# Four seams of an attention and feed-forward kernel: a later wait for three vectors, another order of loads and gates between two batches, rows ahead of constants at the start, half rows at the end

## The diff under test

Four places are edited. (1) VectorE waits for bo, gamma and beta in `second_norm` of a batch's first block and no longer before the block's sums. (2) Between the batches SyncE issues row tiles 4 to 11 of batch 1 after down chunks 12, 13, 15, 16, 18, 19, 21 and 22 and no longer after each of 11 to 18, and two raw weights after 19 and 21 and no longer after 13 and 14; ScalarE takes the four banks in the order 2, 3, 0, 1, and TensorE waits for the first two of them before it writes ps_j and for all four only before its first `values`. (3) At the start the first two row tiles are issued ahead of the five constants, ScalarE does one `Ln` before its first real one, and the waits for constants move to their first users. (4) The last block's gates, products, sums and stores go by halves of rows (512 columns) with a second buffer for the gate and for the input rows, which is loaded ahead, and a one-column Silu stands ahead of the wait for the last product.

```diff
--- before.py
+++ after.py
@@ -391,6 +391,10 @@
     GAM = f32(63488, 1024)
     XR = f32(65536, 1024)
     BO = f32(67584, 1024)
+
+    GT2 = f32(57344, 1024)
+    XR2 = f32(59392, 1024)
+    LAST = B_PER_CORE * NBLK - 1
     psd = [pso, pss, psj[0], psj[1]]
     sets = [pb[0:4], psd]
 
@@ -436,9 +440,10 @@
                 sp.nop().then_inc(fence, 1)
                 sp.wait_ge(fence, NENG * (f + 1))
 
-            for dst, src in ((idf_s, idf_in), (tri_s, tri_in),
-                             (blk_s, blk_in), (cneg_s, cneg_in), (bcols, bqkv_in)):
-                sp.dma_start(out=dst[:, :], in_=src[:, :]).then_inc(ld_const, 16)
+            def constants():
+                for dst, src in ((idf_s, idf_in), (tri_s, tri_in),
+                                 (blk_s, blk_in), (cneg_s, cneg_in), (bcols, bqkv_in)):
+                    sp.dma_start(out=dst[:, :], in_=src[:, :]).then_inc(ld_const, 16)
 
             def raw(b, n):
                 if n > 1:
@@ -494,6 +499,8 @@
                 if b == 0:
                     for tt in range(16):
                         rows(b, tt)
+                        if tt == 1:
+                            constants()
                         if tt in (1, 2, 6, 7):
                             raw(b, (1, 2, 6, 7).index(tt))
                     for n in range(4, 6):
@@ -612,24 +619,31 @@
                     for hc in range(RING, NHC):
                         down(N + 1, hc)
                         if blk == NQB - 1 and b == 0:
-                            if 11 <= hc < 19:
-                                rows(1, hc - 7)
-                            if hc in (13, 14):
-                                raw(1, hc - 11)
+
+                            if hc in (12, 13, 15, 16, 18, 19, 21, 22):
+                                rows(1, 4 + (12, 13, 15, 16, 18, 19, 21, 22).index(hc))
+                            if hc in (19, 21):
+                                raw(1, hc // 2 - 7)
                 N = b * NBLK + NBLK - 1
                 if b == 0:
                     for tt in range(12, 15):
                         rows(1, tt)
-                store(b, N, 0)
-                residual(b, N, 1)
-                if b == 0:
+                    store(b, N, 0)
+                    residual(b, N, 1)
                     rows(1, 15)
-                store(b, N, 1)
-                if b == 0:
+                    store(b, N, 1)
                     for n in range(4, 6):
                         raw(1, n)
+
+            sp.wait_ge(t_o, (LAST + 1) * 4)
+            sp.dma_start(out=XR2[:, :], in_=x_rows(x_in, B_PER_CORE - 1, 15)).then_inc(ld_xr, 16)
+            for m in range(4):
+                i, cols = m // 2, slice((m % 2) * 512, (m % 2 + 1) * 512)
+                sp.wait_ge(v_out, LAST * 2 + m + 1)
+                sp.dma_start(out=A(y_out, (B_PER_CORE * T - 256 + i * 128) * D + (m % 2) * 512, [[D, 128], [1, 512]]),
+                             in_=S[i][:, cols]).then_inc(st_y[i], 16)
             for i in range(2):
-                sp.wait_ge(st_y[i], 16 * NBLK * B_PER_CORE)
+                sp.wait_ge(st_y[i], 16 * NBLK * B_PER_CORE + 16)
             end(0)
 
         @block.gpsimd
@@ -815,7 +829,7 @@
                     turned(b, tt)
                     if b > 0 and tt == 8:
 
-                        pe.wait_ge(a_sg, NBLK * 4)
+                        pe.wait_ge(a_sg, NBLK * 4 - 2)
                     n = tt - AFTER_TILE[b]
                     if n >= 0:
                         for key, half in SLOT0[2 * n:2 * n + 2]:
@@ -829,6 +843,9 @@
                         scores(b, g)
                     for key, half in pieces_at(g):
                         piece(b, key, half)
+                    if g == 1 and b > 0:
+
+                        pe.wait_ge(a_sg, NBLK * 4)
                     if g > 0:
                         values(b, g - 1)
 
@@ -998,26 +1015,31 @@
                     if tt in at:
                         prep(b, at.index(tt))
                     if b > 0 and tt == 9:
-                        for m in range(4):
+                        for m in (2, 3, 0, 1):
                             gates(NBLK * b - 1, m)
+                    if b == 0 and tt == AFTER_TILE[b] + 3:
+                        act.wait_ge(ld_const, 80)
                     if tt > AFTER_TILE[b] + 2:
                         evac(b, SLOT0_DONE[tt - AFTER_TILE[b] - 3])
 
             def gates(N, m):
                 act.wait_ge(t_dn, (N + 1) * NHC)
-                if m % 2 == 0 and N * 2 + m // 2 > 0:
-                    act.wait_ge(v_sg, N * 2 + m // 2)
+
+                turn = m // 2 if N != NBLK - 1 else 1 - m // 2
+                if m % 2 == 0 and N * 2 + turn > 0:
+                    act.wait_ge(v_sg, N * 2 + turn)
                 if m == 0 and N % NBLK == 0:
 
                     act.wait_ge(v_ol, (N // NBLK + 1) * NQE)
                 act.activation(GT[:, (m % 2) * 512:(m % 2 + 1) * 512], psd[m][:, 0:512], AF.Silu,
                                scale=1.0 / 127.0).then_inc(a_sg, 1)
 
-            act.wait_ge(ld_const, 80)
+
+            act.wait_ge(v_eps, 1)
+            act.activation(ln_s[:, 15:16], eps_s[:, 0:1], AF.Ln)
             for b in range(B_PER_CORE):
 
                 if b == 0:
-                    act.wait_ge(v_eps, 1)
                     normalise(0)
 
                 for key in SLOT0_DONE[15 - AFTER_TILE[b]:]:
@@ -1139,9 +1161,13 @@
                     root(N + 1)
                 if b == 0:
                     normalise(1)
-                else:
-                    for m in range(4):
-                        gates(NBLK * B_PER_CORE - 1, m)
+
+            act.activation(ln_s[:, 0:1], eps_s[:, 0:1], AF.Silu)
+            act.wait_ge(t_dn, (LAST + 1) * NHC)
+            act.wait_ge(v_sg, LAST * 2)
+            for m in range(4):
+                act.activation((GT, GT2)[m // 2][:, (m % 2) * 512:(m % 2 + 1) * 512], psd[m][:, 0:512], AF.Silu,
+                               scale=1.0 / 127.0).then_inc(a_sg, 1)
             end(0)
 
         @block.vector
@@ -1221,10 +1247,12 @@
                     at = (4, 5, 7, 8)
                     if tt in at:
                         prep(b, at.index(tt))
+                    if b == 0 and tt == AFTER_TILE[b] + 3:
+                        ve.wait_ge(ld_const, 80)
                     if tt > AFTER_TILE[b] + 2:
                         low(b, SLOT0_DONE[tt - AFTER_TILE[b] - 3])
                     if b > 0 and tt in (9, 10):
-                        gated(NBLK * b - 1, tt - 9)
+                        gated(NBLK * b - 1, 10 - tt)
                     if b > 0 and tt in (11, 13):
                         output(NBLK * b - 1, tt // 13)
                     if tt > 13:
@@ -1274,18 +1302,17 @@
 
             def gated(N, i):
                 k = N * 2 + i
-                ve.wait_ge(a_sg, N * 4 + i * 2 + 2)
+                ve.wait_ge(a_sg, N * 4 + (i if N != NBLK - 1 else 1 - i) * 2 + 2)
                 ve.wait_ge(v_s, k + 1)
                 ve.tensor_mul(S[i][:, :], S[i][:, :], GT[:, :]).then_inc(v_sg, 1)
 
             def output(N, i):
                 k = N * 2 + i
-                ve.wait_ge(v_sg, k + 1)
+                ve.wait_ge(v_sg, k + 1 if N != NBLK - 1 else N * 2 + 2)
                 ve.wait_ge(ld_xr, 16 * (k + 1))
                 ve.tensor_add(S[i][:, :], S[i][:, :], XR[:, :]).then_inc(v_out, 1)
 
             ve.memset(eps_s[:, :], 1e-5).then_inc(v_eps, 1)
-            ve.wait_ge(ld_const, 80)
             for b in range(B_PER_CORE):
 
                 if b == 0:
@@ -1392,6 +1419,8 @@
                                   hb[:, :, 0, cols]).then_inc(v_hlo, 1)
 
                 def second_norm(N):
+                    if N % NBLK == 0:
+                        ve.wait_ge(ld_vec, 48 * (N // NBLK + 1))
                     for m in range(4):
                         i = m // 2
                         cols = slice((m % 2) * 512, (m % 2 + 1) * 512)
@@ -1418,7 +1447,6 @@
                         ve.wait_ge(v_yg, k + 1)
                         ve.tensor_add(S[i][:, :], S[i][:, :], BET[:, :]).then_inc(v_s, 1)
 
-                ve.wait_ge(ld_vec, 48 * (b + 1))
                 ve.wait_ge(st_x, 16 * 3 * (b + 1))
                 for blk in range(NQB):
                     N = b * NBLK + blk * 2
@@ -1455,10 +1483,15 @@
                     second_norm(N + 1)
                 if b == 0:
                     normalise(1)
-                else:
-                    for i in range(2):
-                        gated(NBLK * B_PER_CORE - 1, i)
-                        output(NBLK * B_PER_CORE - 1, i)
+
+            ve.wait_ge(v_s, LAST * 2 + 2)
+            ve.wait_ge(ld_xr, 16 * (LAST * 2 + 2))
+            for m in range(4):
+                i, cols = m // 2, slice((m % 2) * 512, (m % 2 + 1) * 512)
+                ve.wait_ge(a_sg, LAST * 4 + m + 1)
+                ve.tensor_mul(S[i][:, cols], S[i][:, cols], (GT, GT2)[i][:, cols]).then_inc(v_sg, 1)
+                ve.wait_ge(v_sg, LAST * 2 + m + 1)
```

(1 more changed line is left out.)

## The computation

```python
xn = layernorm(x)                                # x: 16 x 2048 x 1024, f32
q, k, v = split_heads(xn @ Wq + bq), ...         # 16 heads of 64
o = softmax(causal(q k^T / 8)) v
s = layernorm(o @ Wo + bo) * gamma + beta
h = silu(xn @ wg^T) * (xn @ wu^T)                # int weights / 127, hidden 3072
x = x + s * silu(h @ wd^T)
```

## The kernel as it stood

| | |
|---|---|
| time, median of 3 runs | 4479.78 us (4477.03 to 5229.04) |
| the profiled execution: its own time / span of its slowest core | 4499.54 / 4497.9 us |
| spans of the eight cores | 4469.3 to 4497.9 us |
| TensorE matmul busy | 4253.9 us, 95% of the span |
| VectorE, ScalarE busy | 62%, 33% |
| chain that ended last | PE 82%, issue 6%, DVE 6%, ACT 5%, DMA 1% |
| TensorE busy and granted clock, 0 to 60 us | 36.30 of 60 us, 1.00 |
| the same, 1130 to 1165 us (attention to first block, batch 0) | 22.12 of 35 us, 0.79 |
| the same, 3370 to 3410 us (the same place, batch 1) | 23.84 of 40 us, 0.83 |
| the same, 2250 to 2300 us (end of batch 0) | 36.07 of 50 us, 0.91 and 0.89 |
| the same, 4470 to 4498 us (end) | 10.61 of 28 us, 0.78 |

### Its profile

The page is one execution under the profiler, slowest core; times in us unless marked ns, Lnnn a source line. Parts: engine busy times, 40 slices in busy tenths (PEclk is TensorE's granted clock), DMA queues, the critical chain, the costliest instruction groups (busy, mean ns, idle before and its releaser), DMA issues.

```text
span 4497.9 us, 88842 instructions; the slowest of 8 cores (4469.3 to 4497.9 us)
## 1 busy us (share of the span) xinstructions
PE 4253.9 (95%) x32192; PEld 2536.4 (56%) x32192; DVE 2768.5 (62%) x4393; ACT 1503.2 (33%) x2076; POOL 499.4 (11%) x700
## 2 busy tenths in 40 slices
PE   7999999996899999999989999999968999999998
PEld 5444444442775857758454444444427668485673
DVE  6677767777554664646456666676675646465462
ACT  5444445546211211112244444445462112021120
POOL 0355555553000000000000000000000000000000
PEclk9999999999889999999999999999999999999999
DMA  5333333333454645545441010010025645455544
GB/s 161 88 71 80 71 73 85 63 69 98 136 169 136 191 145 152 178 136 165 150 150 52 27 32 25 27 36 18 20 76 162 188 139 170 144 175 160 147 125 133
DMA packets 255374, 497.81 MB, mean 111 GB/s; under 512 B 31842, under 2 KB 77156, under 8 KB 252004
## 3 DMA queue, kind: packets, MB, share of 16 engines
q1 hardware_dynamic: 231140, 448.07, 33.0%
q0 software_dynamic: 23808, 44.06, 5.4%
HBM read 418.61 MB, written 81.79 MB: 111 GB/s over the span
## 4 chain that ended last, share of the span: by engine, by line
PE 82%; issue 6%; DVE 6%; ACT 5%; DMA 1%; SPq 0%; DVEq 0%; ACTq 0%
PE ps_sc L886 13%; PE ps_j L698 13%; PE ps_sc L906 7%; PE ps_j L923 7%; PE ps_j L886 7%; PE ps_o L780 6%; PE ps_j L709 6%; PE ps_sc L753 6%; PE ps_s L923 4%; PE ps_o L923 4%; PE ps_s L886 3%; PE ps_o L886 3%; DVE arena_r L1344 3%; PE ps_s L790 2%; ACT arena_r L1052 2%
## 5 line engine op out<-in xcount | busy, mean ns | idle before, releaser
L1052 ACT ACTIVATE arena_r<-ps_sc,negm_s 128x1024 f32<-128x1024 f32 (+2 forms) x640 | 601.0, 984 | 921.1 <-PE ps_sc L753 851.6
L698 PE MATMUL ps_j<-arena_x,arena_r 128*128 128x512 bf16 x3072 | 701.1, 381 | 24.5 <-DVE arena_r L1173 18.4
L1344 DVE TENSOR_TENSOR arena_r<-arena_r 128x1024 bf16<-128x1024 f32 (+2 forms) x640 | 674.1, 1091 | 5.7 <-DVE arena_r L1338 0.5
L1338 DVE CAST arena_r<-arena_r 128x1024 bf16<-128x1024 f32 (+2 forms) x616 | 384.2, 626 | 440.9 <-ACT arena_r L1052 402.6
L698 PEld LDWEIGHTS ps_j<-arena_x,arena_r 128*128 128x128 bf16 x3072 | 286.3, 98 | 402.5 <-issue 85.0
L780 PE MATMUL ps_o<-arena_r 128*64 128x512 bf16 (+3 forms) x3840 | 421.4, 355 | 62.1 <-DVE arena_r L1344 54.3
L753 PE MATMUL ps_sc<-arena_r 64*128 64x512 bf16 (+3 forms) x3840 | 411.8, 348 | 12.6 <-ACT arena_r L1052 12.6
L886 PE MATMUL ps_sc<-arena_r 128*128 128x256 bf16 x3072 | 407.3, 277 | 2.6 <-ACT arena_r L1087 2.6
L1379 DVE TENSOR_TENSOR arena_r<-arena_r,ps_sc 128x256 f32<-128x256 f32 x672 | 281.4, 419 | 188.5 <-PE ps_sc L886 163.6
L709 PE MATMUL ps_j<-arena_r,arena_x 128*128 128x256 bf16 x3072 | 356.2, 274 | 43.4 <-DVE mx_s L1183 24.3
L923 PE MATMUL ps_j<-arena_r,arena_x 128*128 128x512 bf16 x1536 | 396.0, 380 | 0.0
(11 more groups left out here) (110 smaller groups left out, 5096.2 us busy)
## 6 DMA issues: line engine op xcount, KB each, us to landing
arena_r<-scr_gu SPq DMA_DIRECT2D x672, 256.0 KB, 3.4
arena_r<-scr_wd SPq DMA_DIRECT2D x384, 256.0 KB, 2.7
arena_r<-x SPq DMA_DIRECT2D x64, 512.0 KB, 4.3
arena_r<-sums SPq DMA_DIRECT2D x256, 64.0 KB, 2.0
scr_o<-arena_r SPq DMA_DIRECT2D x128, 128.0 KB, 1.9
arena_r<-scr_o SPq DMA_DIRECT2D x32, 512.0 KB, 5.2
y<-arena_r SPq DMA_DIRECT2D x32, 512.0 KB, 2.9
scr_x<-arena_x SPq DMA_DIRECT2D x6, 2048.0 KB, 10.3
```

The costliest lines, as they stand in the source:

```text
L698: ins = pe.matmul(bank[:, 0:512], w[kind][:, dc * 128:(dc + 1) * 128], xn(hl, dc, i * 512, 512), start=m == 0, stop=m == 23)
L1052: act.activation(PF32[h][:, 512 - n0:512 + n1], psc[:, h * 1024 + 512 - n0:h * 1024 + 512 + n1], AF.Exp, bias=negm_s[:, (u % 2) * 2 + h:(u ...
L1338: ve.tensor_copy(PH[G % 2][h][:, part], PF32[h][:, part]).then_inc(v_cast, 1)
L1344: ve.tensor_sub(PL[G % 2][h][:, part], PF32[h][:, part], PH[G % 2][h][:, part]).then_inc(v_ph, 1)
```

## A guess before measuring

TensorE, busy 95% of the span, was the bound, so only its standstills and slow clock could be won: about 20, 14, 3 and 5 us, together 42; 4480 less 42 is 4438, predicted 4439 us, range 4424 to 4460.

## Measured

Change in run time: -0.79%.

The kernel became faster by less than one per cent: the ratio of times after to before is 0.9921, with a 95% interval of 0.9897 to 0.9945, which is 35 us of 4477 us (25 to 46 us). The two executions after that are compared took 4441.10 and 4441.53 us, those before 4475 to 4480 us. The plain median of the runs after, 4817 us, can't be used: in most of them the four cores of one die ran at a lower clock, also in the profiled one, so the profile after is read on cores 4 to 7.

What follows compares the result with a forecast made beforehand.

Steps and rivals of the forecast that it cites:

- The vectors: After attention, both batches: VectorE's sums begin about 11 us earlier once the wait for three vectors moves; about 20 us together.
- Its slow clock: After attention: the eight products after each wait took 1.87 us against 1.04 later, so about 1 us more goes.
- The wait for weight chunks behind the vectors: After attention: the vectors still queue ahead of the next weight chunks, costing 1 to 3 us of new waiting per batch.
- Spread row tiles at the seam: Between the batches: spread loads remove nearly all of TensorE's 9.4 us waits for down weights and some 3 us slow clock.
- Gates in the order 2, 3, 0, 1: Between the batches: with banks 2 and 3 first, about 1.7 us remain of TensorE's 4.6 us wait for the gates.
- The start: Kernel start: first rows issued some 2.2 us earlier, 1.28 us table load off the first tile's chain, following tiles follow; about 3 us.
- The end: Kernel end: 3.43 us of waiting for input rows and table load go, halves overlap gate, product and store; about 5 us.
- The way to a slower or unchanged kernel: After attention and seam: transfers limit, loads stay late, extra instructions add 2 us, ending at 4482 us; no separate chance given.

## Review

### Why the prediction was right, and which of its terms were not

The forecast was 4439 us, from a sum of 42 us, and the measured time is 4441 us, 35 us (25 to 46) below the kernel before by the ratio of 0.9921. The mechanism of the largest term was right. That the sum came out so near is in part luck: one term that was too small partly makes up for three that were too large.

The main cause of the gain is VectorE's later wait for bo, gamma and beta. Made alone, it took 27 us (14 to 40) off the kernel; with it put back into the whole change, the gain fell from 35 to 15 us. Before, TensorE stood for 8.8 to 11.7 us in each batch because VectorE waited for vectors that only the norm needs, and then ran its products, eight at a time, in 1.86 to 1.92 us where the same ones take 1.04 us at a granted clock of 1.00.

- **The vectors, about 20 us in both batches: right in kind, some 3 to 6 us too small.** The stretch from the first gate-and-up product to the first output projection shortened by 12.6 and 10.0 us in the whole change, and by 13.4 and 12.2 us with this edit alone. Its slow clock was counted as 1 us per batch; by the starts of the groups, 1.66 to 1.71 us apart and not 0.87, it cost 1.4 to 2.8 us, as it lasted for nearly two to nearly four groups. The wait for weight chunks behind the vectors, counted as 1 to 3 us per batch, was there with 0 to 4.1 us and mostly under 2 us. The Trainium skill ("DMA: Bandwidth & Descriptors", Queues, rings and completion order) says that each DMA engine takes descriptors in ring order; by that rule chunks issued behind the vectors come late, and the trace agrees: on core 7 after, the ten weight chunks (`scr_gu`) issued behind them took 8.8 us (median) from issue to landing, where the median over the kernel is 3.4 us, and TensorE waited 1.57 us for one of them.
- **Spread row tiles at the seam, nearly all of 9.4 us of waits and 3 us of slow clock behind them, some 11 to 12 us: only 6 to 9.** This is the step that failed: nearly all of the waits for down weights did go, but the same edit moved two raw weights from after down chunks 13 and 14 to after 19 and 21, and I did not follow what ScalarE does with them. ScalarE makes the high part of a raw weight between two row tiles. It now stood 8.0 us for two of them on core 7, 5.2 us of it in one piece, the rows behind came late, and TensorE's waits for rows grew from 1.6 to 5.0 us. With the two raw weights issued after chunks 15 and 17 ScalarE's wait was gone, and the stage from the first output projection of batch 0 to its last down product fell from 956.0 to 950.4 us. That is 14.8 us less than the 965.2 us before, and 11 to 12 less than in the two runs that left the seam as it was (961.8 and 962.6 us): with the raw weights in time the edit gives what was forecast for it or more.
- **Gates in the order 2, 3, 0, 1, about 1.7 us left of 4.6: right on the wait, wrong on its worth.** The wait fell to 2.0 us and the gap between the last down product and the first projection from 5.8 to 3.3 us. The projections that follow grew by as much: with the edits of the seam alone both stretches sum to 106.7 us, as before. In them ScalarE and VectorE still turn rows and make low parts in their own order, and TensorE, 2.5 us earlier, waits for them: 3.0 us for VectorE's low parts where it was 1.8, and 2.3 us for rows where it was 0.5. A wait was taken from an engine that then ran into its suppliers. This is read from the waits; no run has the order of the gates by itself.
- **The start, about 3 us: only 0.7.** The first transpose did begin 3.6 us earlier on core 7 (11.72 against 15.29 us), but the third row tile landed only at 14.06 us and VectorE waited 3.41 us for it. I followed the first tile's chain and not the next tiles' loads. The first 60 us move 163 GB/s both before and after; with all four rows ahead of the constants the wait went to the fifth tile and the first projection came at 35.9 us, against 37.5. The start's edit was not run alone; its 0.7 us is a difference of medians, with 37.1 to 40.4 us over the cores before and 35.7 to 37.8 us after.
- **The end, about 5 us: right.** From the last product to the end of the span it was 17.8 us, and 12.8 after. Made alone this edit gave the same 12.8. On core 7 it divides so: the gates start 1.47 us behind the start of the last group of products and not 2.46, the last store is issued about 3.3 us sooner after that, and it lands 0.6 us faster. Of the table load of 1.28 us, 1.0 us left the path. The Trainium skill ("ScalarE: Activation LUTs", What ACT_TABLE_LOAD costs) gives about 1283 ns for the load and 1380 ns for a drain with it; the trace agrees with the first, while before the change the load started 0.13 us after the last products had ended and the gate 0.02 us after the load, so that no such drain shows on this path, and here the measurement decides.
- **The way to a slower or unchanged kernel, transfers that come as late as before whatever their order,** did not come about. Of the waits for down weights at most 1.3 us is left on any core read, and the waits for weight chunks after attention stayed at 4.1 us or less, where a wait of 8.8 to 11.7 us had been.

### What to carry to other kernels

A wait stands best in front of the first instruction that needs its data: one moved line was worth at least 20 of 35 us here, because it had held an engine whose results free TensorE's banks. When loads in one queue are reordered, follow each moved load to the engine that uses it, as a load that is moved back to make room becomes the next wait (two raw weights, 5.6 us here). And a wait taken from one engine counts only if its suppliers can keep the new pace: read the stage behind it too, where the 2.5 us won at the gates were given back.

### What the runs showed of the hardware that was not expected

In the profiled execution before, cores 6 and 7 took 189 and 187 us for the first products of batch 0 where the six others took 161 to 163. Their products waited no longer (10.1 us on core 7); they were slower. The stretches of core 7 and of core 5 before, both with TensorE busy throughout (length in us, then busy us of PE, PEld, DVE, ACT and POOL with instructions, granted clock, share of DMA, GB/s):

```profile
1165.00:1210.00 45.00, 45.00 (x345) 37.28 (x344) 28.32 (x54) 11.81 (x16) 0.00 (x0) 0.81 0.43 143
1255.00:1300.00 45.00, 45.00 (x345) 37.29 (x343) 26.25 (x52) 9.49 (x13) 0.00 (x0) 0.81 0.67 202
```

```profile
1165.00:1210.00 45.00, 45.00 (x410) 40.13 (x409) 31.30 (x60) 16.38 (x21) 0.00 (x0) 0.99 0.48 152
1255.00:1300.00 45.00, 45.00 (x415) 40.30 (x414) 30.45 (x63) 10.65 (x14) 0.00 (x0) 1.00 0.51 161
```

With a granted clock of 0.81 core 7 did 345 products in 45 us, and core 5 with 1.00 did 415. On cores 6 and 7 it came 6 to 8 us after the end of the wait for the sums, but in the three runs that keep that wait (the whole change with the vectors' wait put back, the seam's edits alone, the end's edits alone) no core of 24 shows it, so the wait alone doesn't bring it about.

The profiled execution after has the same clock though this kernel no longer has that wait, and again on two neighbouring cores at a time. Cores 0 and 2 of the die that ran at the lower clock, in the stretches 100 to 900 and 3800 to 4500 us:

```profile
100.00:900.00 800.00, 790.00 (x5433) 362.22 (x5431) 498.67 (x674) 321.39 (x426) 339.58 (x474) 0.81 0.32 68
3800.00:4500.00 700.00, 697.40 (x4912) 480.27 (x4910) 373.79 (x675) 116.83 (x172) 0.00 (x0) 1.00 0.50 154
```

```profile
100.00:900.00 800.00, 753.88 (x6183) 372.20 (x6249) 574.21 (x769) 374.10 (x495) 401.45 (x557) 1.00 0.36 77
3800.00:4500.00 700.00, 695.36 (x3975) 434.91 (x4001) 297.78 (x529) 95.26 (x144) 0.00 (x0) 0.81 0.41 124
```

Core 1 goes with core 0 (0.81, then 1.00) and core 3 with core 2 (1.00, then 0.81). So a mean clock of 0.955 to 0.962 over these four cores is no evenly lower clock: each has one long stretch at 0.81, and two neighbours have it together while the other two of their die run at 1.00. What brings it about stays open. In the profiled execution before, the 25 us that cores 6 and 7 lost in this way are why its span, 4497.9 us, is longer than the timed runs, and no part of them belongs to the gain.
